# Contiguous row sums, a second routing placed inside its attention, and register loads of sixteen in a two-layer attention and mixture-of-experts kernel

## What was changed

Row sums: instead of one strided reduction over 8, 6 or 4 rows, a tile's rows are added by contiguous halves (1024, 512 and 256 elements, or 768, 256 and 256), each add waiting for the one before; in layer 1 GpSimd takes the first half-add of the odd tiles. The half sums of layer 0 are put at other steps of attention 1, one by one. Routing of layer 1: all four units are routed inside the attention's loop, which gets three more rounds; the scatters begin at step 13. TensorE loads expert numbers 16 at a time. The destinations of the next four blocks are worked out in three parts during the four blocks before. Routing of layer 0 comes some steps earlier, in smaller parts. The first weight loads of layer 1 move behind the sums of layer 0, as does the load of the shared expert. The new `lift` tile is filled and not used; `p16_made` returns the wait that stood there.

```diff
-XS_RING, Y_RING, Y2_RING, IDX = 8, 4, 3, 4
+XS_RING, Y_RING, Y2_RING, IDX, LOADS = 8, 4, 3, 4, 16
 ...
-                sp.wait_ge(cf["g_ps"], LAST[0])
-                for first in range(0, 8, 4):
-                    tiles_in(1, first, 4, cw["gu1"])
-                sp.wait_ge(cf["x_sh"], NT)
-                shared_in(1)
                 layer_out(0)
                 for t in range(NT):
                     sums_in(0, t)
-                    if 2 <= t < 6:
-                        tiles_in(1, 4 * t, 4, cw["gu1"])
+                    if t >= 2:
+                        tiles_in(1, 4 * (t - 2), 4, cw["gu1"])
+                shared_in(1)
 ...
                 def experts_of(layer, b):
-                    n = min(IDX, BLOCKS[layer] - b)
+                    n = min(LOADS, BLOCKS[layer] - b)
 ...
-                    if kind == "routed" and index % IDX == 0:
+                    if kind == "routed" and index % LOADS == 0:
 ...  # TensorE, attention 1 (ScalarE and VectorE follow the same steps)
-                for i in range(2 * NT + 6):
+                for i in range(2 * NT + 9):
+                    u, at = divmod(i - 10, 4)
+                    if at == 0 and 0 <= u < NT // 2:
+                        route(1, u)
 ...
-                    u, at = divmod(i - 8, 4)
-                    if at == 3 and u >= 0:
-                        x_transposed(1, u)
-                    elif at == 0 and u >= 1:
-                        route(1, u - 1)
-                    elif at == 2 and u >= 1:
-                        rank(1, u - 1)
+                    if at == 3 and 0 <= u + 1 < NT // 2:
+                        x_transposed(1, u + 1)
+                    elif at == 1 and 0 <= u < NT // 2:
+                        rank(1, u)
                 for i in range(LAST[1] - FIRST[1] + 2):
-                    if i == 1:
-                        rank(1, 2)
-                    elif i == 2:
-                        x_transposed(1, 3)
-                    elif i == 4:
-                        route(1, 3)
-                    elif i == 7:
-                        rank(1, 3)
-                    elif i == 11:
+                    if i == 5:
                         spread(1)
                     ffn(1, i)
 ...
-                    if q < end and routed(q) and units[q][2] % IDX == 0:
-                        goes_to(q)
+                    if q < end and routed(q):
+                        b = units[q][2]
+                        if b == 0:
+                            for part in range(3):
+                                goes_to(layer, 0, part)
+                        if b % IDX and b - b % IDX + IDX < BLOCKS[layer]:
+                            goes_to(layer, b - b % IDX + IDX, b % IDX - 1)
+
+                def pooled(layer, t):
+                    return t >= 2 if layer == 0 else t % 2 == 1
 
                 def routed_sum(layer, t):
 
-                    k = TOP[layer]
+                    n = TOP[layer] // 2 * D
+                    y = y2[:, t % Y2_RING, :]
                     dve.wait_ge(cf["x_sh"], NT * (layer + 1))
-                    if layer == 0 and t >= 2:
-                        k = k // 2
-                        dve.wait_ge(cf["half"], t - 1)
+                    if pooled(layer, t):
+                        dve.wait_ge(cf["half"], sum(1 for i in range(layer * NT + t + 1) if pooled(i // NT, i % NT)))
                     else:
                         dve.wait_ge(*y2_landed(layer, t))
-                    step(dve.tensor_reduce(acc[:, t % 2, :], y2[:, t % Y2_RING, 0:k * D].rearrange("p (k d) -> p d k", k=k),
-                                           AX.X, ALU.add))
+                        step(dve.tensor_tensor(y[:, 0:n], y[:, 0:n], y[:, n:2 * n], ALU.add))
+                    if layer == 0:
+                        step(dve.tensor_tensor(y[:, 0:2 * D], y[:, 0:2 * D], y[:, 2 * D:4 * D], ALU.add))
+                    else:
+                        step(dve.tensor_tensor(y[:, D:2 * D], y[:, D:2 * D], y[:, 2 * D:3 * D], ALU.add))
+                    step(dve.tensor_tensor(acc[:, t % 2, :], y[:, 0:D], y[:, D:2 * D], ALU.add))
                     dve.tensor_tensor(x[:, t, :], x[:, t, :], acc[:, t % 2, :], ALU.add).then_inc(cf["sum"], 1)
 ...  # GpSimd, attention 1
-                half_sum(2)
-                half_sum(3)
+                half_sum(0, 2)
                 sent = 0
-                for i in range(2 * NT + 6):
+                for i in range(2 * NT + 5):
                     if 1 <= i <= 2 * NT:
                         normalize1(i - 1)
-                    if i in (1, 5, 9):
+                    if i in (2, 6, 10):
                         u = i // 4 + 1
                         norm_rstd(pool, step, 2 * u, u, cn[1]["stats"], cn[1]["rstd"], 1.0 / SCALE1 ** 2)
-                        if u < 3:
-                            half_sum(2 * u + 2)
-                            half_sum(2 * u + 3)
+                    if i in (0, 2, 3, 6, 7):
+                        half_sum(0, (3, 0, 4, 5, 0, 0, 6, 7)[i])
 ...
-                    if i >= 15:
-                        for j in range(3):
-                            scatter(1, sent)
-                            sent += 1
+                    for j in range((0, 1, 1, 1, 2, 3, 3, 2)[max(0, i - 12)] if i < 20 else 0):
+                        scatter(1, sent)
+                        sent += 1
 ...
+                for t in range(1, NT, 2):
+                    half_sum(1, t)
```

More of the change, by code:

```diff
@@ L130, in build @@
         half = sb("half", [P, NT])
+        lift = sb("lift", [P, 1])
         warm = sb("warm", [P, NT])
@@ L339, in _ @@
                 step = Chain(pool, c1["pool"])
+                pool.memset(lift[:, :], LIFT)
                 pool.memset(zeros[:, :], 0.0).then_inc(c1["zeros"], 1)
@@ L716, in build, with p16_made @@
         stored = sem("stored")
+        def p16_made(s):
+            return c2["p16"], s + 1
         def pT_landed(s):
@@ L740, in turn @@
                 def turn(s):
-                    sp.wait_ge(c2["p16"], s + 1)
+                    sp.wait_ge(*p16_made(s))
                     if s >= PT_RING:
@@ L1092, in _ @@
                     if 1 <= w <= 3:
-                        if at == 6:
+                        if at == 5:
                             o_transposed(w - 1)
-                        elif at == 9:
+                        elif at == 7:
                             project(w - 1)
-                        elif at == 14:
+                        elif at == 11:
                             x_transposed(0, w - 1)
-                        elif at == 17:
+                        elif at == 13:
                             route(0, w - 1)
-                        elif at == 25:
+                        elif at == 23:
                             rank(0, w - 1)
@@ L1154, in exp @@
                     if s >= 2:
-                        act.wait_ge(c2["p16"], s - 1)
+                        act.wait_ge(*p16_made(s - 2))
                     act.activation(e[:, s % 2, :], bank(s_bank(s), 2), ACT.Exp, bias=nmax[:, s % S_RING:s % S_RING + 1],
@@ L1244, in _ @@
                     if 1 <= w <= 3:
-                        if at == 8:
+                        if at == 7:
                             o_out(w - 1)
+                        elif at == 11:
+                            norm_apply(act, 2 * w - 2, w - 1, cn[0]["rstd"], cn[0]["xn"])
                         elif at == 13:
-                            norm_apply(act, 2 * w - 2, w - 1, cn[0]["rstd"], cn[0]["xn"])
-                        elif at == 16:
                             x_out(0, w - 1)
-                        elif at == 19:
+                        elif at == 15:
                             route_out(0, w - 1)
@@ L1264, in _ @@
                 norm_apply(act, 0, 0, cn[1]["rstd"], cn[1]["xn"])
-                for i in range(2 * NT + 6):
+                for i in range(2 * NT + 9):
+                    u, at = divmod(i - 9, 4)
+                    if at == 0 and 0 <= u < NT // 2:
+                        norm_apply(act, 2 * u, u, cn[2]["rstd"], cn[2]["xn"])
                     if i < 2 * NT and i % 4 == 3 and i // 4 < 3:
@@ L1271, in _ @@
                         turned1(i - 2)
[L1272 to L1275, removed]
+                    if at == 0 and 0 <= u < NT // 2:
                         x_out(1, u)
-                    elif at == 0 and u >= 1:
-                        route_out(1, u - 1)
+                    elif at == 1 and 0 <= u < NT // 2:
+                        route_out(1, u)
                 for i in range(LAST[1] - FIRST[1] + 2):
[L1280 to L1285, removed]
                     ffn(1, i)
@@ L1354, in choose0 @@
                         step(dve.tensor_tensor(n2, one[2], one[3], ALU.min))
+                    elif part == 2:
                         dve.tensor_tensor(t1, m1, m2, ALU.max)
@@ L1357, in choose0 @@
                         step(dve.tensor_tensor(hi2, n1, n2, ALU.max))
-                    elif part == 2:
```

(149 more changed lines are left out.)

## What the kernel has to compute

```python
x = x + tanh(g_xattn[0]) * L0_xattn(layernorm(x), ctx, ...)
x = x + tanh(g_ffn[0])   * L0_ffn(layernorm(x), ...)      # 32 experts, top 8 by groups
x = x + tanh(g_xattn[1]) * L1_xattn(layernorm(x), ctx, ctx)
x = x + tanh(g_ffn[1])   * L1_ffn(layernorm(x), ...)      # 32 experts, top 6

# an MoE: routing weights, a sum over the chosen experts, and a shared expert
combine = top_k weights of sigmoid(x @ gate), normalised
routed  = sum_e combine[:, e] * ((silu(x @ Wg[e]) * (x @ Wu[e])) @ Wd[e])
out     = routed + (silu(x @ sg) * (x @ su)) @ sd
```

## The kernel as it stood

| quantity | before |
| --- | --- |
| median time of 3 runs | 987.59 us |
| profiled execution: own time, span | 984.37 us, 982.6 us |
| mean granted TensorE clock | 0.813 |
| busy: TensorE (PE) | 733.7 us, 75% |
| busy: VectorE (DVE) | 584.8 us, 60% |
| busy: GpSimd (POOL) | 499.9 us, 51% |
| busy: ScalarE (ACT) | 444.1 us, 45% |
| mean DMA traffic, highest of 40 slices | 179 GB/s, 347 GB/s |
| load of 768 KB of `y_dram` into a slot (8 of them) | 4.5 us to landing |

### One profiled run, no edit

One profiled execution on the slowest core, in us unless ns is written; L12 is line 12 of the kernel. 1 busy time (PEld: TensorE's weight loads), 2 busy tenths in 40 slices (PEclk: granted clock), 3 DMA queues, 4 the chain that ended last, 5 costly groups with the idle time before them and its releaser, 6 DMA issues.

```text
span 982.6 us, 19955 instructions
## 1 busy us (share of the span) xinstructions
PE 733.7 (75%) x5595; PEld 541.8 (55%) x5595; DVE 584.8 (60%) x1344; ACT 444.1 (45%) x1057; POOL 499.9 (51%) x579
## 2 busy tenths in 40 slices
PE   4638787667776875999999999537487649998940
PEld 4625445445444664777777777324355537777730
DVE  5998878968878272444444444275665615454538
ACT  4537777566674211444444444224462105555630
POOL 4433766588887632333333333235558754555530
PEclk9867758576585797999999999855776879999985
DMA  8905999799998875666665666682006435555546
GB/s 288 331 1 108 183 168 161 130 213 208 197 185 170 249 238 176 200 191 210 193 198 180 201 185 193 219 347 112 0 2 190 166 122 161 187 161 185 177 156 203
DMA packets 221971, 175.49 MB, mean 179 GB/s; under 512 B 146586, under 2 KB 200810, under 8 KB 220842
## 3 DMA queue, kind: packets, MB, share of 16 engines
q1 hardware_dynamic: 207866, 132.52, 53.2%
q0 software_dynamic: 13728, 41.17, 11.6%
q10 hardware_dynamic: 272, 0.52, 0.2%
HBM read 87.92 MB, written 52.69 MB: 143 GB/s over the span
## 4 chain that ended last, share of the span: by engine, by line
POOL 28%; issue 25%; DVE 13%; PE 10%; DMA 9%; ACT 6%; SPq 0%; POOLq 0%; DVEq 0%; ACTq 0%
POOL y_dram L1690 14%; POOL xs_dram L1680 6%; DMA pT<-p 5%; ACT e L1156 5%; DVE acc L1545 4%; POOL p L1667 3%; DVE nmax L1297 3%; PE psum L993 2%; POOL W L1706 2%; PE psum L982 1%; DMA y_dram<-ybuf,idxi 1%; PE psum L1026 1%; PE psum L860 1%; POOL W L1698 1%; DMA W<-y_dram 1%
## 5 line engine op out<-in xcount | busy, mean ns | idle before, releaser
L1690 POOL DMA_INDIRECT y_dram<-ybuf,idxi x174 | 166.9, 959 | 231.4 <-ACT ybuf L1205 224.5
L1493 DVE COPY hT<-psum 88x256 f32<-88x256 f32 (+2 forms) x214 | 74.2, 347 | 241.4 <-PE psum L1005 241.2
L993 PE MATMUL psum<-W,xTs 128*128 x696 | 195.3, 403 | 11.1 <-issue 7.4
L1156 ACT ACTIVATE e<-psum,nmax 128x1024 f32<-128x1024 f32 x128 | 142.5, 1114 | 76.0 <-POOL p L1667 41.9
L1297 DVE TENSOR_REDUCE nmax<-psum 128x1 f32<-128x1024 f32 x128 | 153.5, 1220 | 36.2 <-PE psum L860 23.5
L1667 POOL TENSOR_SCALAR p<-e 128x1024 f16<-128x1024 f32 x128 | 134.5, 1051 | 76.5 <-ACT e L1156 49.9
L860 PE MATMUL psum<-kstack,qstack 128*128 128x512 bf16 x256 | 111.2, 531 | 44.5 <-ACT e L1156 42.1
L1680 POOL DMA_INDIRECT xs_dram<-xaug,posi x112 | 110.3, 985 | 49.2 <-issue 33.2
L993 PEld LDWEIGHTS psum<-W,xTs 128*128 128x128 f32 x696 | 115.0, 191 | 36.2 <-issue 16.3
L1195 ACT ACTIVATE sg<-psum 128x176 f32<-128x176 f32 (+2 forms) x214 | 61.0, 285 | 150.3 <-PE psum L993 83.5
L1205 ACT ACTIVATE ybuf<-psum,dot 128x256 f32<-128x256 f32 x174 | 82.4, 474 | 101.1 <-PE psum L1026 100.7
(11 more groups left out here) (238 smaller groups left out, 1223.2 us busy)
## 6 DMA issues: line engine op xcount, KB each, us to landing
xs<-xs_dram SPq DMA_DIRECT2D x174, 160.0 KB, 3.2
W<-in_wffn SPq DMA_DIRECT2D x17, 1024.0 KB, 7.0
xs_dram<-zeros SPq DMA_DIRECT2D x2, 5120.0 KB, 25.4
oT<-in_wffn SPq DMA_DIRECT2D x96, 88.0 KB
osb_v<-in_wffn SPq DMA_DIRECT2D x94, 88.0 KB
W<-y_dram SPq DMA_DIRECT2D x8, 1024.0 KB, 6.4
W<-y_dram SPq DMA_DIRECT2D x8, 768.0 KB, 4.5
W<-in_wffn SPq DMA_DIRECT2D x4, 768.0 KB
```

Source lines behind the costliest of these rows:

```text
L993: last = pe.matmul(out, xTs[:, n % 2, k, :], Wv[layer][:, k, :, :, bass.DynSlice(of_block[q], 1), :], start=k == 0, stop=k == KD - 1)
L1156: act.activation(e[:, s % 2, :], bank(s_bank(s), 2), ACT.Exp, bias=nmax[:, s % S_RING:s % S_RING + 1], accum_out=esum[:, t, head:head + 1] ...
L1690: pool.indirect_dma_start(y_dram[layer][:, :], bass.IndirectOffsetOnAxis(idxi[:, slot:slot + 1], 0), ybuf[:, b % Y_RING, :], None).then_in ...
```

## Expected

Four stages had different limits: TensorE in layer 0's blocks, sums before attention 1, scatter issue, and loads in the tail. Gains summed to 26 us, less 4 for routing, giving 966 us (951 to 980).

## On the chip

Change in run time: +4.3%.

The changed kernel takes 1029.12 us (median of 9 runs, 1023.23 to 1033.48) where the kernel before took 987.14 in the same series: a ratio of 1.0428, 95% interval 1.0406 to 1.0451. The profiled execution of the change has a span of 1031.1 us at a mean granted clock of 0.785, against 982.6 us at 0.813.

The account below looks back on a forecast made before the run.

Parts of the forecast that it names:

- The register loads: Expert blocks: nothing to gain in layer 0, where TensorE is full; in layer 1 fewer but longer loads save 3 us.
- adverse case: Sixteen-register loads stall TensorE some 3 us in eleven places, routing delays attention 1: near 995 us; chance of slower 0.07.
- The row sums before attention 1: Before attention 1: contiguous sums of two and six tiles save some 5 us, earlier half sums about 5 more.
- half sums that start earlier: Before attention 1: two pairs of GpSimd half sums, 4.60 us a pair on the chain, start earlier and save about 5 us.
- The scatters: The 64 us of scatters: starting two steps earlier, with all units routed in time, they end about 7 us earlier.
- less 4 for routing: Attention 1: 4 us taken off the gains for routing work that now lies between its steps.
- The tail: Final 33 us: VectorE's 24.7 us falls to about 12 plus final adds, but three slots wait for loads; 6 us gained.
- The spread destinations: Layer 0's expert blocks: destinations worked out in parts give nothing, since TensorE is busy 234.5 of 236 us.

## Review

### Why the prediction was wrong

The main cause of the loss is the register load of sixteen expert numbers on TensorE's own queue. With that one number put back to four, and all else as changed, the kernel took 978.37 us instead of 1029.12; with that one number raised to sixteen in the kernel before, that kernel took 1041.97 us instead of 983.80 in the same series.

The forecast was 966 us (951 to 980), from gains of 10 us in the row sums before attention 1, 7 in the scatters, 3 in layer 1's expert blocks and 6 in the tail, less 4. Point by point:

**The register loads.** The forecast gave them 3 us of gain in layer 1, fewer gaps but longer ones, and in layer 0 it said only that nothing could be won, since TensorE was busy 234.5 of 236 us. This step failed: the two stages of expert blocks lost 33.2 us in layer 0 and 16.7 in layer 1. A stage that is full of TensorE's work is where a new stall costs most, and the change did put one there. The loads stand in line with the matmuls of the same engine. Four values fitted behind queued work in layer 0, sixteen did not: TensorE stood still 3.6 to 4.2 us at each of six loads there, and 5.1 to 5.3 us at four of the five in layer 1. From eight to sixteen values the gap grew from 0.86 to 3.62 us in layer 0, 0.35 us for one more value, so that some 1.9 us of a load were hidden there (8 x 0.345 - 0.86, an estimate from these two).

**The clock.** The forecast's adverse case had the mechanism, stalls of 3 us in eleven places, and still ended at 995 us; being slower at all had a chance of 0.07. It priced the gap alone, and at 3 us where the eleven gaps came to 46.6, 4.2 us each. Behind most of these gaps TensorE's granted clock was at its lower level: at five of the six loads in layer 0 the first four gate matmuls then took 2.71 us instead of 1.35. The whole of the two stages shows what this cost. The first two lines are layer 0, with loads of sixteen and with loads of four put back, the other two layer 1 (us, then busy us of TensorE, its weight loads, VectorE, ScalarE and GpSimd, the granted clock, DMA share, GB/s):

```profile
383.85:671.66 287.81, 255.97 (x1152) 186.46 (x1152) 101.43 (x314) 101.99 (x286) 91.25 (x95) 0.93 0.51 158
379.14:634.13 254.99, 243.60 (x1152) 179.31 (x1152) 102.78 (x314) 101.88 (x286) 91.33 (x95) 0.98 0.58 179
...
838.65:997.86 159.21, 130.56 (x723) 112.57 (x723) 62.46 (x263) 79.78 (x238) 75.75 (x79) 0.89 0.46 146
800.27:941.45 141.18, 122.37 (x723) 104.99 (x723) 63.24 (x263) 79.53 (x238) 75.70 (x79) 0.98 0.53 165
```

With loads of four put back, the gaps ahead of the gate matmuls fell from 46.6 us to 14.8, which is 31.8; TensorE's busy time for the same matmuls fell by 12.4 us in layer 0 and 8.2 in layer 1, which is 20.6. Together this is 52.4 us, and the two stages became 50.8 us shorter (32.8 and 18.0), as much as the medians of the two kernels differ. The parting of layer 1's 18.0 us into gap and clock is rough: in the kernel before, at the same mean clock of 0.98, TensorE's busy time in this stage was 127.0 us and not 122.4, with gaps of 10.8 us. With loads of eight, whose gaps were 0.9 to 2.4 us, the clock mostly held, and that kernel took 997.8 us.

**The row sums before attention 1.** The contiguous adds came out as priced or below: on VectorE 1.22, 0.69 and 0.42 us for 1024, 512 and 256 elements, where one reduction of eight rows took 3.60. But the 5 us from half sums that start earlier do not show: the changed kernel's chain of waits (start us, us, what) still holds four of GpSimd's half sums between its normalising steps, 9.3 us together, where the kernel before had two pairs of 4.60:

```profile
676.87 1.24 DVE W L1551
...
700.04 2.31 POOL W L1706
702.34 1.83 POOL W L1714 x4
704.17 2.32 POOL W L1706
...
719.13 2.31 POOL W L1706
721.43 1.83 POOL W L1714 x4
723.26 2.32 POOL W L1706
```

**The scatters.** They were to gain 7 us by starting two steps earlier. Counted from the end of layer 0's blocks, the first one did start 17.6 us earlier (84.0 us after it, not 101.6), but the time that mattered did not move. The timeline of GpSimd shows only three before the last normalising step, as many as in the kernel before, and 45 in a row behind it. The diff says as much: one scatter at each of steps 13, 14 and 15 and the next ones behind the normalising of step 16, where the kernel before sent three at step 15.

```profile
755.70 1.11 POOL L1687 DMA_INDIRECT xs_dram<-xaug,posi  x1 [0.17 <-issue]
...
762.99 1.05 POOL L1687 DMA_INDIRECT xs_dram<-xaug,posi  x1 [0.17 <-issue]
...
768.52 1.05 POOL L1687 DMA_INDIRECT xs_dram<-xaug,posi  x1 [0.17 <-issue]
769.89 1.84 POOL L1714 TENSOR_SCALAR W<-W,a1rs 128x256 f32<-128x256 f32 x4 [0.32 <-DVE a1rs L1577]
...
774.66 1.11 POOL L1687 DMA_INDIRECT xs_dram<-xaug,posi  x1 [0.17 <-issue]
```

From that step's end to the last scatter it took 60.6 us before and 60.3 after. Sums, attention and scatters together gained 7.4 us, and 7.1 of it lie ahead of that step, in the attention's loop; 13 net had been forecast, 17 less 4 for routing, and 6 of these for the loop. That the loop's part came out near its forecast is in part luck, since half of the 10 us counted for the sums does not show; which share of the 7.1 is the adds' is not shown.

**The tail.** The forecast had the right limit, three slots that wait for their loads, and a gain of 6 us that did not come, although VectorE's work fell from 24.68 us to 15.35: 33.2 us after, 32.1 before. VectorE had taken 3.1 us a tile, back to back. Now a slot is loaded, halved on GpSimd in the odd tiles, added up and only then loaded again, and the chain of waits goes through that round:

```profile
997.99 4.21 DMA W<-y_dram
...
1004.21 1.78 DVE x L1557
...
1009.74 6.34 DMA W<-y_dram
...
1016.15 1.80 POOL W L1706
```

A load of 6.3 us, GpSimd's 1.8 and three adds of 0.42 make about 9.4 us for three tiles, 3.1 a tile (an estimate from this one round), which is what VectorE alone needed before. The work got cheaper, and a round with a transfer in it took its place as the limit.

**The spread destinations.** The forecast gave them nothing in layer 0. With the loads of four put back, layer 1's blocks took 141.2 us against 142.5 in the kernel before, and layer 0's 255.0 against 254.6: at most 1.3 us in one stage.

### What to carry to other kernels

A register load is an instruction in the queue of its engine: price it by the number of its values, and ask how much work is queued in front of it, before grouping loads. Several short loads that hide behind queued matmuls were cheaper here than one long one that did not, and on TensorE a long gap was paid a second time at the lower clock. A stage where an engine is fully busy can gain nothing from work taken off other engines, but it can lose by everything that is put into that engine's own queue.

### What the runs showed of the hardware

- A value loaded into a TensorE register cost 0.31, 0.25 and 0.31 us a block in layer 1 with loads of two, four and eight (1.72, 1.67 and 1.73 us a block against 1.42 without a load), and 0.35 us between eight and sixteen in layer 0. That these loads wait for one another rather than overlap is read only from the gaps growing with the number of values.
- Behind gaps of 3.62 and 5.12 us TensorE's granted clock was 0.50, the lower of its two levels. Of nine gaps of 2.1 to 2.4 us with loads of eight, seven were followed by 1.00 and two by a stretch at 0.50; shorter gaps ahead of loads of two left it at 1.00.
- One VectorE add of 256 elements, 0.42 us elsewhere, took 2.00 us beside a half-add of GpSimd that had begun 0.08 us earlier, and ended just behind it (timeline of the changed kernel's tail):

```profile
1004.13 1.80 POOL L1706 TENSOR_TENSOR W<-W 128x768 f32<-128x768 f32 x1 [7.72 <-DMA W<-y_dram]
1004.21 2.00 DVE L1557 TENSOR_TENSOR x<-x,acc 128x256 f32<-128x256 f32 x1
```

  The Trainium skill's page "SBUF — State Buffer" (section "SBUF: two separate sides") says that a VectorE operation with two inputs in SBUF and a GpSimd operation that reads SBUF take turns at a pair of ports that one of them holds for its whole instruction. By that rule the add waits for GpSimd's 1.80 us, and the trace agrees: 2.00 us instead of 0.42.
